# Attention loop of a gated mLSTM and mixture kernel: gate chain reordered, weight pieces in three operations each, a cast moved to ScalarE, norm steps moved within the loop

### What is the reference?

```python
# x: (8, 512, 256); ctx: (8, 512, 256); 8 heads of 32; 9 experts, hidden 704, top 2
def mlstm(q, k, v):                       # per sequence of 512 tokens
    ifg = concat([q, k, v])
    ig, fg = (ifg @ igate_w.T + igate_b).T, (ifg @ fgate_w.T + fgate_b).T
    cs = cumsum(log_sigmoid(fg))
    log_D = where(tril, cs[:, :, None] - cs[:, None, :], -inf) + ig[:, None, :]
    m = max(log_D, -1)
    C = (q k^T / sqrt(32)) * exp(log_D - m)
    n = maximum(abs(C.sum(-1)), exp(-m))
    h = (C / (n + 1e-6)) @ v
    return layernorm(h) * ln_scale
x = x + tanh(g_xattn) * mlstm(layernorm(x), ctx, ctx)
xn = layernorm(x)
scores = sigmoid(xn @ gate.T + bias); top 2 of 9, weights normalised to sum 1
x = x + tanh(g_ffn) * sum_e cw[:, e] * (silu(xn @ w1[e].T) * (xn @ w3[e].T)) @ w2[e].T
```

### Which lines change?

In the gate chain VectorE forms the chunk-end differences first, then the inputs of the exponentials, and the bf16 remainders of the maximum last; the exponentials are taken in the order gdx, gE, gw, gn, their stores go in between the stores of the bf16 parts, and one constant copy (`mx_act(act, 1)`) moves into stage A. The GpSimd half of a weight piece becomes three operations on a third of the columns each. The bf16 upper half of the values moves from GpSimd to ScalarE. VectorE takes the statistics of chunk t before the state update and the products. The reciprocal deviation and the bias of chunk t are formed in slot t, not t + 1, and the normalising activations stand first in ScalarE's slot. Weight pieces are spread over 29 slots (none in 13, 30 and 31), with three of them ahead of the loop, not four.

```diff
--- before.py
+++ after.py
@@ -50,7 +50,7 @@
 STEPS = FULL + HALF
 NQ = 2 * FULL + HALF
 W3 = 3
-NAHEAD = 4
+NAHEAD = 3
 YW = D + 16
 SKIP = 8192.0
 LN_EPS, N_EPS, TOP_EPS = 1e-5, 1e-6, 1e-20
@@ -329,15 +329,17 @@
             nc.scalar.activation(g2[:, :], g1[:, :], ACT.Exp, scale=-1.0).then_inc(g_act, 1)
             act.wait_ge(g_act, 2)
             nc.scalar.activation(g3[:, :], g2[:, :], ACT.Ln, bias=one_c[0:BH, 0:1]).then_inc(g_act, 1)
-            for n in range(2):
-                w_store(act, n)
-                w_hi_act(act, n + 2)
-            mx_act(act, 1)
-            act.wait_ge(g_dve, 14)
+            w_store(act, 0)
+            w_store(act, 1)
+            w_hi_act(act, 2)
+            act.wait_ge(g_dve, 6)
+            nc.scalar.activation(gdx[:, :], gd[:, :], ACT.Exp).then_inc(g_act, 1)
+            act.wait_ge(g_dve, 9)
+            nc.scalar.activation(gE[:, :], g2[:, :], ACT.Exp).then_inc(g_act, 1)
+            act.wait_ge(g_dve, 10)
             nc.scalar.activation(gw[:, :], g1[:, :], ACT.Exp).then_inc(g_act, 1)
+            act.wait_ge(g_dve, 11)
             nc.scalar.activation(gn[:, :], g3[:, :], ACT.Exp, scale=-1.0).then_inc(g_act, 1)
-            nc.scalar.activation(gdx[:, :], gd[:, :], ACT.Exp).then_inc(g_act, 1)
-            nc.scalar.activation(gE[:, :], g2[:, :], ACT.Exp).then_inc(g_act, 1)
             act.wait_ge(g_col, 1)
             for k in range(2):
                 src = bank[:, 2 + k, 0:NC * BH].rearrange("p (c b h) -> p b c h", c=NC, b=NB)
@@ -348,7 +350,7 @@
                     nc.scalar.activation(dst, src, ACT.Identity, bias=neps_c[:, 0:1]).then_inc(g_cols, 1)
 
         def g_pe_all(pe):
-            pe.wait_ge(g_act, 5)
+            pe.wait_ge(g_act, 7)
             for k, src in enumerate((gw, gn)):
                 for c in range(NC):
                     mm = nc.tensor.transpose(bank[:, 2 + k, c * BH:(c + 1) * BH], src[:, c * P:(c + 1) * P],
@@ -376,21 +378,20 @@
             m_end = ends(gm)
             me = c4(gm)[:, :, P - 1]
 
+            V.memset(gd[:, 0:1], 0.0).then_inc(g_dve, 1)
+            V.tensor_tensor(gd[:, 1:NC], me[:, 0:NC - 1], me[:, 1:NC], ALU.subtract).then_inc(g_dve, 1)
             V.tensor_scalar(mp[0][:, :], gm[:, :], -1.0, None, ALU.mult).then_inc(g_dve, 1)
-            dve.wait_ge(g_dve, 5)
-            V.scalar_tensor_tensor(r2[:, :], gm[:, :], -1.0, mp[0][:, :], ALU.mult, ALU.subtract).then_inc(g_dve, 1)
-            V.memset(gd[:, 0:1], 0.0).then_inc(g_dve, 1)
-            dve.wait_ge(g_dve, 6)
-            V.tensor_copy(mp[1][:, :], r2[:, :]).then_inc(g_dve, 1)
-            V.tensor_tensor(gd[:, 1:NC], me[:, 0:NC - 1], me[:, 1:NC], ALU.subtract).then_inc(g_dve, 1)
-            dve.wait_ge(g_dve, 8)
-            V.tensor_tensor(mp[2][:, :], r2[:, :], mp[1][:, :], ALU.subtract).then_inc(g_dve, 1)
-
-            V.tensor_tensor(c4(g1), c4(ga), m_end.to_broadcast([BH, NC, P]), ALU.subtract).then_inc(g_dve, 1)
             V.memset(g2[:, 0:P], 0.0).then_inc(g_dve, 1)
             V.tensor_tensor(c4(g2)[:, 1:NC, :], m_end[:, 0:NC - 1, :].to_broadcast([BH, NC - 1, P]), c4(gm)[:, 1:NC, :],
                             ALU.subtract).then_inc(g_dve, 1)
+            V.tensor_tensor(c4(g1), c4(ga), m_end.to_broadcast([BH, NC, P]), ALU.subtract).then_inc(g_dve, 1)
             V.tensor_tensor(g3[:, :], cs[:, :], gm[:, :], ALU.add).then_inc(g_dve, 1)
+            dve.wait_ge(g_dve, 7)
+            V.scalar_tensor_tensor(r2[:, :], gm[:, :], -1.0, mp[0][:, :], ALU.mult, ALU.subtract).then_inc(g_dve, 1)
+            dve.wait_ge(g_dve, 12)
+            V.tensor_copy(mp[1][:, :], r2[:, :]).then_inc(g_dve, 1)
+            dve.wait_ge(g_dve, 13)
+            V.tensor_tensor(mp[2][:, :], r2[:, :], mp[1][:, :], ALU.subtract).then_inc(g_dve, 1)
 
         def g_pool(pool):
 
@@ -408,14 +409,15 @@
             for k in range(3):
                 sp.wait_ge(g_pl, (1, 3, 4)[k])
                 sp.dma_start(a_d[:, k, :, :], ap[k][:, :]).then_inc(g_am, 16)
-                sp.wait_ge(g_dve, (5, 8, 10)[k])
+                sp.wait_ge(g_dve, (7, 13, 14)[k])
                 sp.dma_start(m_d[:, :, k, :], mp[k][:, :]).then_inc(g_am, 16)
+                if k == 0:
+                    sp.wait_ge(g_act, 4)
+                    sp.dma_start(dec_d, gdx[:, :]).then_inc(g_dec, 16)
+                    sp.wait_ge(g_act, 5)
+                    sp.dma_start(e_d, gE[:, :]).then_inc(g_e, 16)
 
         def g_e_sync(sp):
-            sp.wait_ge(g_act, 6)
-            sp.dma_start(dec_d, gdx[:, :]).then_inc(g_dec, 16)
-            sp.wait_ge(g_act, 7)
-            sp.dma_start(e_d, gE[:, :]).then_inc(g_e, 16)
             sp.wait_ge(g_dec, 16)
             for j in range(HG):
                 src = dec_d.rearrange("(b g j) c -> j b g c", g=2, j=HG)[j:j + 1]
@@ -448,6 +450,11 @@
             for j in range(HG):
                 sp.dma_start(EB[b % 2][DH * j:DH * (j + 1), :, :], src[j:j + 1].to_broadcast([DH, 2, S])).then_inc(b_e[b % 2], 16)
 
+        PIECE = {}
+        for t in range(NT):
+            if t not in (13, 30, 31) and len(PIECE) + NAHEAD < NT:
+                PIECE[t] = len(PIECE) + NAHEAD
+
         def w_sync(sp, n):
             w = n % 2
             ge(sp, w_hi, n - 1)
@@ -470,7 +477,11 @@
             w = n % 2
             ge(pool, w_hi, n + 1)
             ge(pool, w_out[w], 16 * (n // 2))
-            nc.gpsimd.tensor_tensor(whl[w][:, 1, :], wst[w][:, :], whl[w][:, 0, :], ALU.subtract).then_inc(w_lo, 1)
+            third = WCH // 3
+            for i in range(3):
+                cols = slice(i * third, (i + 1) * third)
+                ins = nc.gpsimd.tensor_tensor(whl[w][:, 1, cols], wst[w][:, cols], whl[w][:, 0, cols], ALU.subtract)
+            ins.then_inc(w_lo, 1)
 
         def b_s_pe(pe, t):
             b, c = t // NC, t % NC
@@ -538,13 +549,15 @@
                 ge(act, b_C, 2 * t + g + 1)
                 nc.scalar.copy(Ch[2 * (t % 2) + g][:, :], Cm[t % 2][g][:, :]).then_inc(b_Ch, 1)
 
+        def b_vh_act(act, t):
+            b = t // NC
+            ge(act, b_kv[b % 2], b // 2 * 16 + 16)
+            ge(act, b_h, t - 1)
+            nc.scalar.copy(vp[t % 2][:, 0, :, :].rearrange("p h e -> p (h e)"), vv(t)).then_inc(b_vh, 1)
+
         def b_v_pool(pool, t):
-            b = t // NC
-            ge(pool, b_kv[b % 2], b // 2 * 16 + 16)
-            ge(pool, b_h, t - 1)
+            ge(pool, b_vh, t + 1)
             v3 = vv(t).rearrange("p (h e) -> p h e", e=DV)
-            nc.gpsimd.tensor_copy(vp[t % 2][:, 0, :, :], v3).then_inc(b_vh, 1)
-            ge(pool, b_vh, t + 1)
             nc.gpsimd.tensor_tensor(vp[t % 2][:, 1, :, :], v3, vp[t % 2][:, 0, :, :], ALU.subtract).then_inc(b_vl, 1)
 
         def b_kw_pool(pool, t):
@@ -736,39 +749,42 @@
                 c_T_pe(pe, t - 4)
 
         def slot_act(act, t):
+            if 0 <= t - 1 < NT:
+                c_hn_act(act, t - 1)
+            if 0 <= t - 3 < NT:
+                c_y_act(act, t - 3)
             if 1 <= t + 2 < NT:
                 b_exp_act(act, t + 2)
+            if 1 <= t + 1 < NT:
+                b_vh_act(act, t + 1)
             if 0 <= t - 5 < NT:
                 c_yc_act(act, t - 5)
             if t >= 9 and (t - 9) % NC == 0:
                 c_lg_act(act, (t - 9) // NC)
-            if 0 <= t - 1 < NT + 2:
-                c_rs_act(act, t - 1)
+            if 0 <= t < NT + 2:
+                c_rs_act(act, t)
+            if t in PIECE:
+                w_store(act, PIECE[t] - 1)
+            if t - 1 in PIECE and PIECE[t - 1] == NT - 1:
+                w_store(act, NT - 1)
             if 0 <= t + 2 < NT:
                 b_ch_act(act, t + 2)
-            n = t + NAHEAD
-            if t >= 0 and n < NT:
-                w_hi_act(act, n)
-            if 0 <= t - 1 < NT:
-                c_hn_act(act, t - 1)
-            if 0 <= t - 3 < NT:
-                c_y_act(act, t - 3)
-            if t >= 0 and n < NT + 1:
-                w_store(act, n - 1)
+            if t in PIECE:
+                w_hi_act(act, PIECE[t])
 
         def slot_dve(dve, t):
             if 0 <= t < NT:
                 b_h_dve(dve, t)
+            if 0 <= t < NT:
+                c_sth_dve(dve, t)
+            if 0 <= t - 2 < NT:
+                c_stx_dve(dve, t - 2)
             if 0 <= t + 1 < NT - 1:
                 b_st_dve(dve, t + 1)
             if 0 <= t + 2 < NT:
                 b_c_dve(dve, t + 2)
-            if 0 <= t - 1 < NT + 2:
-                c_nb_dve(dve, t - 1)
-            if 0 <= t < NT:
-                c_sth_dve(dve, t)
-            if 0 <= t - 2 < NT:
-                c_stx_dve(dve, t - 2)
+            if 0 <= t < NT + 2:
+                c_nb_dve(dve, t)
             if 0 <= t + 2 < NT:
                 b_cl_dve(dve, t + 2)
 
@@ -781,19 +797,19 @@
                 b_v_pool(pool, t + 1)
             if 0 <= t - 1 < NT:
                 c_pool(pool, t - 1)
-            if t >= 0 and t + NAHEAD < NT:
-                w_pool(pool, t + NAHEAD)
```

(21 more changed lines are left out.)

### What does the profiler show before the change?

The page is one execution under the profiler, slowest core; times in us unless marked ns, Lnnn a source line. Parts: engine busy times, 40 slices in busy tenths (PEclk is TensorE's granted clock), DMA queues, the critical chain, the costliest instruction groups (busy, mean ns, idle before and its releaser), DMA issues.

```text
span 817.9 us, 17752 instructions
## 1 busy us (share of the span) xinstructions
PE 690.3 (84%) x6018; PEld 546.7 (67%) x6018; DVE 543.4 (66%) x1389; ACT 373.4 (46%) x941; POOL 402.4 (49%) x370
## 2 busy tenths in 40 slices
PE   1982978988989987316899999999999999999993
PEld 1541545655655655204798998898988989899893
DVE  8717779879789788795556555565655555555551
ACT  4334457476566655325443434344433444444441
POOL 5025387877877877102045344444453443534523
PEclk9995555555555555556999999999999999999997
DMA  9722777777877862127289789798797977969752
GB/s 290 244 70 83 233 236 237 249 252 232 268 232 247 260 205 90 53 67 272 89 243 287 243 242 311 209 297 254 228 313 215 284 253 233 318 205 278 261 155 51
DMA packets 85816, 179.69 MB, mean 220 GB/s; under 512 B 14881, under 2 KB 48546, under 8 KB 85730
## 3 DMA queue, kind: packets, MB, share of 16 engines
q1 hardware_dynamic: 63202, 140.10, 52.8%
q0 software_dynamic: 13824, 18.43, 10.3%
q10 hardware_dynamic: 8704, 20.06, 6.7%
HBM read 140.93 MB, written 38.67 MB: 220 GB/s over the span
## 4 chain that ended last, share of the span: by engine, by line
PE 56%; POOL 19%; issue 11%; DVE 10%; ACT 2%; DMA 2%; POOLq 0%; DVEq 0%; ACTq 0%
PE bank L1080 48%; POOL whl L473 8%; POOL x L704 3%; POOL vp L548 2%; POOL qE L564 2%; PE bank L304 2%; PE bank L1074 2%; PE bank L307 2%; POOL kw L556 2%; POOL vp L546 1%; DMA w_d<-whl 1%; DVE R L975 1%; PE bank L317 1%; DVE gd L385 1%; DVE Qe L972 1%
## 5 line engine op out<-in xcount | busy, mean ns | idle before, releaser
L1080 PE MATMUL bank<-xh,w 128*128 128x256 bf16 (+1 forms) x1760 | 266.5, 262 | 9.7 <-DVE xl L1136 4.9
L1080 PE MATMUL bank<-xl,w 128*128 128x256 bf16 (+1 forms) x880 | 221.8, 262 | 0.0
L1062 POOL DMA_INDIRECT out<-res,TS x72 | 115.7, 1606 | 213.5 <-DVE res L1197 140.4
L1153 ACT ACTIVATE sg<-bank 128x256 f32<-128x256 f32 (+1 forms) x240 | 86.6, 361 | 228.6 <-PE bank L1080 225.0
L1080 PEld LDWEIGHTS bank<-xh,w 128*128 128x128 bf16 x1760 | 165.1, 98 | 27.9 <-issue 11.9
L1183 DVE TENSOR_TENSOR hf<-sg,bank 128x256 f32<-128x256 f32 (+1 forms) x200 | 78.8, 394 | 119.8 <-ACT sg L1153 117.2
L1080 PE MATMUL bank<-w,hh 128*128 128x256 bf16 x864 | 140.0, 273 | 0.0
L1053 POOL DMA_INDIRECT xg<-y_d,TG x72 | 72.2, 1002 | 79.0 <-DVE TS L1010 48.4
L473 POOL TENSOR_TENSOR whl<-wst,whl 128x1224 bf16<-128x1224 f32 x32 | 80.0, 2501 | 46.8 <-ACT whl L461 46.8
L1080 PE MATMUL bank<-w,hlo 128*128 128x256 bf16 x360 | 98.1, 273 | 0.0
L1147 ACT CAST hh<-hf 128x256 bf16<-128x256 f32 (+1 forms) x240 | 90.4, 377 | 13.0 <-DVE hf L1185 11.1
(11 more groups left out here) (222 smaller groups left out, 1155.6 us busy)
## 6 DMA issues: line engine op xcount, KB each, us to landing
w<-w_d SPq DMA_DIRECT2D x40, 1408.0 KB
w<-w_d SPq DMA_DIRECT2D x40, 768.0 KB
wst<-in_wts SPq DMA_DIRECT2D x32, 612.0 KB, 4.3
w_d<-whl ACTq DMA_DIRECT2D x32, 612.0 KB, 5.5
vb<-in_kv SPq DMA_DIRECT2D x8, 528.0 KB, 6.6
xa<-in_x SPq DMA_DIRECT2D x8, 512.0 KB, 8.3
kT<-in_kv SPq DMA_DIRECT2D x8, 512.0 KB, 8.8
xc<-in_x SPq DMA_DIRECT2D x8, 512.0 KB, 5.3
```

The source lines that it names most:

```text
L1062: nc.gpsimd.indirect_dma_start(out, bass.IndirectOffsetOnAxis(ap=TS[:, c0:c0 + 1], axis=0), res[w][:, j, :], None, bounds_check=TOK - 1, o ...
L1080: mm = nc.tensor.matmul(dst, l, r, start=(n == 0), stop=(n == len(pairs) - 1))
L1153: nc.scalar.activation(sg[m % 2][0:K, 0:N], bank[0:K, 2 + (NM * w + m) % 4, 0:N], ACT.Silu).then_inc(f_sg, 1)
```

### How long did it take before?

| | |
|---|---|
| timed runs | 819.18 us (819.11 to 819.75) |
| profiled execution, its own time | 819.85 us |
| its span in the trace | 817.9 us |
| first Cm of the attention (L575) | 80.14 us into the span |
| attention loop | to about 330 us into the span |
| busy in 200 to 300 us | PE 88.29, DVE 83.32, POOL 79.94, ACT 63.67 us |
| granted clock, 200 to 300 us | 0.52 of full speed |
| granted clock, 425 to 818 us | 0.99 |

### What did the forecast say?

GpSimd was taken as the loop's chain engine, with TensorE the limit after the change. Terms: 819 - 18 + 1 - 4 - 2 + 1 = 797 us; predicted 798 us, range 786 to 809 us.

### Faster or slower?

The kernel now needs 3.8% less time.

The changed kernel takes 788.97 us (median of 4, 786.28 to 790.31) against 819.46 us before (819.11 to 820.06), a ratio of 0.9621 (95% interval 0.9605 to 0.9638), or 30.5 us less. The forecast was 798 us, 786 to 809 us. The profiled execution took 790.31 us, with a span of 788.5 us.

A forecast was written before the change was run, and what follows sets the result against it.

The forecast's parts named there:

- GpSimd's wait for the activation would go: Attention loop: the earlier norm chain, activation first in ScalarE's slot, takes away most of GpSimd's 1.5 us wait a chunk.
- TensorE as the new limit at about 7.2 us a chunk: Attention loop: TensorE becomes the limit, with some latency; 0.65 us saved on about 28 chunks, 18 us.
- The higher clock: TensorE, when fuller, could be granted a higher clock, for about 785 us; no separate chance given.
- The cast: Attention loop: moving the cast to ScalarE takes 0.54 us a chunk off GpSimd.
- cutting the pieces in three: GpSimd's weight pieces: counted at nothing, since the tiny difference waited 5.94 us, longer than a piece of 2.51 us.
- The gate chain: Ahead of the loop: chunk-end difference first and GpSimd pieces behind the chain save 4 us; remainders still go through DRAM.
- The start of the loop: At the start, the 9.06 us wait for a weight store shrinks, perhaps by 2 us.
- The later pieces at the end: Slots at the end of the loop now carry a weight piece and give 1 us back.
- The constant copy in stage A: Stage A: the constant copy moved there may cost 1 us.
- The slow case: Loop: bias operation waits out whole pieces, VectorE sets 7.9 us a chunk, stage A 3 us longer: 823 us; slower 0.08.

### Why was the prediction right, and where its sum missed?

The measured 788.97 us lies inside the forecast of 786 to 809 us and on the side forecast, but 9 us below the 798 us given as likeliest.

**The main cause.** The gain comes from two parts of the change that belong together: VectorE takes the statistics of a chunk before the state update and the products, and the norm chain (reciprocal deviation, bias, normalising activation) is half a chunk earlier, with the activation first in ScalarE's slot. Put alone on the kernel before, they give 795.81 us, a ratio of 0.9713, against 0.9621 for the whole change. With everything of the change but these two the kernel takes 817.43 us (0.998). Before, the loop hung on a ring over three engines, 8.41 us in the turn that was followed and 7.83 us a chunk on average, in which VectorE's state update waited out GpSimd's weight piece (3.23 us for two operations that can take 0.36 us each), and the activation that GpSimd needed stood behind the casts that depended on it. GpSimd's wait for the activation fell from 38.7 us to 2.2 us in 200 us. That the pair is enough for most of the gain is shown by the run with the pair alone. That the gain is lost without it is shown only with one more link in place: the changed kernel stores a weight piece ahead of the cast of the products on ScalarE, and that store waits for GpSimd.

**Right in part: GpSimd's wait for the activation would go.** The prediction took GpSimd for the engine of the chain, with a wait of 1.5 us a chunk for the activation and a cast of 0.54 us to be moved off it, and expected the earlier norm chain to take away most of the wait. It did. But the wait was one link of a ring that also ran over VectorE and ScalarE; the collision of the state update with the piece was part of it, and the order of the statistics, to which the prediction gave no part, was needed as well. Each of the two parts put back alone cost everything: the norm chain put back gave 820.47 us, the statistics put back 825.02 us, slower than before the change, since ScalarE then waited 2.3 us at a time for statistics that came late.

**Right in the engine, too high in the size: TensorE as the new limit at about 7.2 us a chunk.** This is the term that was mis-sized. The prediction read TensorE's busy 88.29 of 100 us as 6.95 us of work a chunk and put it up to 7.2 us with some latency, for 0.65 us a chunk or 18 us saved. Measured over chunks 2 to 28 are 6.85 us a chunk after 7.83 us, 0.98 us a chunk and 25.5 us in all; over the 28 chunks of the prediction that is 27 us for its 18 us, the 9 us by which the forecast was too high. In four chunks of the kernel after with a granted clock of 0.50, TensorE was busy for 27.78 of 27.86 us and waited for nothing: 6.97 us a chunk, with none of the latency that was added. There it set the chunk, as far as a busy time can show it. That its 6.95 us a chunk is the very figure read before the change is partly luck: over four chunks of the kernel before at the same clock TensorE was busy for 28.69 of 31.49 us, 7.17 us a chunk. So the same work at the same clock was busy for longer while TensorE still had gaps. In stretches of a higher granted clock TensorE was not full (4.88 of 6.80 us at 0.99), and the chunk was hardly shorter.

**The higher clock that was named as the way to a shorter time did not make the gain.** The mean granted clock over chunks 2 to 28 rose from 0.53 to 0.57. But four chunks at 0.50 throughout took 31.49 us before and 27.86 us after, which is 0.91 of the 0.98 us a chunk. And the kernel with the norm chain put back had a mean clock of 0.58 over the same chunks and took 7.77 us for each, that with the statistics put back 0.57 and 7.99 us. What is left, about 2 us over 26 chunks, is shared by the clock and by the one slot without a weight piece, whose chunk took 5.30 us; the two were not separated.

**The cast.** Moved to ScalarE it was worth about 9 us: with the cast back on GpSimd the kernel took 798.19 us (0.9739), GpSimd was busy 97.29 of 100 us against TensorE's 85.04, and the chunk took 7.07 us. So with the cast on it GpSimd is the limit, and not TensorE. The prediction had counted the cast as part of the 18 us. It pays once the ring is open. The cast moved by itself on the kernel before was not run; with the ring closed, the cast and all the rest of the change together left 7.74 us a chunk for 7.83 us.

**Right: cutting the pieces in three is worth nothing.** With whole pieces the kernel takes 787.96 us, within the noise of the changed kernel's 788.97 us. The state update is 694 ns with whole pieces and 635 ns with thirds, but the remainder of the products is 902 ns and 1000 ns, and three thirds take GpSimd 3.02 us instead of 2.56 us. Whether VectorE ever gets in between two thirds no trace shows.

**Nearly right: the terms around the loop.** The gate chain was put at 4 us and brought the first chunk 3.1 us forward by the trace; 1.3 us of that also came with the pair alone (chunk 0 at 86.80 us instead of 88.09 us). The start of the loop was put at 2 us and gave 2.9 us up to chunk 2. The later pieces at the end were to cost 1 us, and 0.75 us was lost between chunks 28 and 31. The constant copy in stage A was to cost 1 us and no cost is seen: the gate chain starts at 59.15 us, and at 59.70 us before the change. A further 1.35 us were given back after the loop, which was not foreseen and was not followed up. The terms added up to 797 us, and 798 us was given.

**What would have made it slower did not occur.** The slow case had the bias operation wait out whole pieces; it fell from 725 ns to 253 ns. Something close to it happened at the remainder of the products behind it, 1000 ns for 722 ns, without setting the chunk.

**Open.** What sets the chunks in which TensorE is not full was not settled. GpSimd is busy 161.00 of the 178.05 us of chunks 2 to 28 and VectorE 160.86 us, so three engines are at 90% or more, and with GpSimd relieved by whole pieces the kernel takes the same time.

### What carries over to other kernels?

When no engine is full, follow one turn of the loop from an operation to its next instance and look for a ring over several engines; what counts is to take one link out of it, and work taken off an engine elsewhere gains little until then. Before an operation is moved ahead in one engine's order, look at where its inputs stand in the order of the other: here each half of a pair of moves, taken out of the changed kernel, left it as slow as before the change or slower. Compare busy shares before and after over the same chunks of work and at the same granted clock; a stretch fixed in time can take in the tail of the loop, and on VectorE and GpSimd busy time also holds waits for each other.

### What did the runs show of the hardware?

- A tiny VectorE operation with two SBUF inputs can wait through several GpSimd operations in a row. In the gate chain before the change the difference of 64x3 elements took 6.02 us; in the new order it started at 63.11 us, under the last of a GpSimd cast (61.88 to 63.47 us), and took 0.38 us. The timeline before:

```profile
66.39 1.21 POOL L405 TENSOR_TENSOR ap<-r,ap 64x512 bf16<-64x512 f32 x1
66.52 6.02 DVE L385 TENSOR_TENSOR gd<-gm 64x3 f32<-64x3 f32 x1
...
67.57 4.94 POOL L473 TENSOR_TENSOR whl<-wst,whl 128x1224 bf16<-128x1224 f32 x2
```

  It began under one GpSimd operation and ended with the third. That is more than the rule of the Trainium skill's page "SBUF — State Buffer", section "Summary: rules for kernel authors", by which the second instruction waits until the first finishes; here the measurement decides.
- VectorE's products, with one input in PSUM and one in SBUF, took 673 to 693 ns in all 52 cases between 100 and 300 us before the change and 673 to 692 ns in all 56 after it, whatever GpSimd did beside them. The state update, with two inputs of 132 columns in SBUF, took 701 to 2654 ns and 356 to 939 ns.
- Cutting a GpSimd operation of 1224 columns in three lengthened it from 2.56 us to 3.02 us in the running loop.
- In one chunk out of four that were looked at the granted clock was 0.99, after a chunk in which TensorE was busy for all of 7.20 us; in the next it was back at 0.50, after TensorE had been busy for 4.88 of 6.80 us. A full chunk did not always bring the higher clock: from 220.20 to 248.06 us TensorE was busy for 27.78 of 27.86 us and the granted clock stayed at 0.50.
